# Attention and top-4 experts on one core: rank matmuls later in the turn, work moved behind the first expert pages, scatters in halves

**Profiler page.** How to read it: one execution, slowest core, us unless ns; L and a number is a source line. 1 busy time by engine, 2 the same in 40 slices (tenths; PEclk the granted TensorE clock), 3 DMA queues, 4 the chain that set the end, 5 groups by cost and what they waited for, 6 DMA issues and landing times.

```text
span 381.9 us, 10140 instructions
## 1 busy us (share of the span) xinstructions
PE 330.4 (87%) x2082; PEld 256.6 (67%) x2083; DVE 274.4 (72%) x1050; ACT 264.7 (69%) x737; POOL 213.7 (56%) x269
## 2 busy tenths in 40 slices
PE   0698999499999999999998639999999999999960
PEld 0475666277666677666543228999999988899850
DVE  6479898467888877877735387776665787887774
ACT  1358888388998888887763436777777766677740
POOL 2424222656565656565555532787777666776670
PEclk9989999889999999999986559999999999999985
DMA  8679400216655555541111144666776878887654
GB/s 243 161 196 345 127 9 14 71 59 182 194 178 175 157 182 161 163 169 58 57 58 58 62 131 114 193 195 180 204 207 204 275 231 276 257 242 225 159 145 157
DMA packets 43907, 61.82 MB, mean 162 GB/s; under 512 B 9427, under 2 KB 34398, under 8 KB 43872
## 3 DMA queue, kind: packets, MB, share of 16 engines
q1 hardware_dynamic: 36240, 44.37, 40.6%
q0 software_dynamic: 7632, 17.07, 12.6%
HBM read 35.83 MB, written 27.53 MB: 166 GB/s over the span
## 4 chain that ended last, share of the span: by engine, by line
PE 66%; issue 11%; DVE 9%; POOL 6%; DMA 3%; ACT 3%; SPq 1%; POOLq 0%; DVEq 0%; ACTq 0%
PE ps L655 16%; PE ps L511 7%; PE ps L486 5%; PE ps L649 5%; PE ps L521 5%; PE ps L534 5%; PE ps L676 4%; PE ps L673 3%; PE ps L661 3%; PE ps L674 3%; POOL slots L1239 3%; PE ps L543 2%; PE ps L577 2%; DMA cst<-const 2%; PE ps L558 2%
## 5 line engine op out<-in xcount | busy, mean ns | idle before, releaser
L1285 POOL DMA_INDIRECT results<-probs,dest x95 | 99.5, 1048 | 49.8 <-issue 25.6
L757 DVE TENSOR_REDUCE qrow<-ps 128x4 fp32r<-128x512 f32 x128 | 86.5, 685 | 18.7 <-PE ps L511 18.0
L1239 POOL DMA_INDIRECT slots<-slotrow,pos x64 | 64.2, 1003 | 50.0 <-ACT slotrow L1113 26.9
L1087 ACT ACTIVATE probs<-ps 128x512 f32<-128x512 f32 x128 | 74.8, 598 | 21.5 <-PE ps L521 20.9
L655 PE MATMUL ps<-guw,probs 128*128 (+1 forms) x380 | 77.5, 327 | 0.3 <-ACT probs L1187 0.3
L511 PE MATMUL ps<-scoring 128*128 128x512 f32 x128 | 60.4, 471 | 1.8 <-DVE qrow L757 1.1
L655 PEld LDWEIGHTS ps<-guw,probs 128*128 128x128 f32 x380 | 59.4, 190 | 0.5 <-ACT probs L1187 0.5
L521 PE MATMUL ps<-scoring 128*128 128x512 f32 x128 | 52.4, 412 | 0.0
L486 PEld LDWEIGHTS ps<-identr,qrow 128*128 128x128 f32 x256 | 42.8, 202 | 10.9 <-issue 6.9
L1006 DVE TENSOR_TENSOR probs<-probs,ps 128x96 f32<-128x96 f32 x95 | 24.1, 254 | 33.1 <-ACT probs L1171 30.4
L486 PE MATMUL ps<-identr,qrow 128*128 128x128 f32 x256 | 42.4, 292 | 4.5 <-POOL qrow L1220 3.5
(11 more groups left out here) (123 smaller groups left out, 616.6 us busy)
## 6 DMA issues: line engine op xcount, KB each, us to landing
krows<-slots SPq DMA_DIRECT2D x95, 132.0 KB
qrow<-results SPq DMA_DIRECT2D x15, 512.0 KB, 4.4
guw<-gate_up SPq DMA_DIRECT2D x16, 384.0 KB
slots<-cst SPq DMA_DIRECT2D x4, 1056.0 KB, 11.3
dw<-down SPq DMA_DIRECT2D x8, 384.0 KB
krows<-ctx_k SPq DMA_DIRECT2D x4, 512.0 KB, 4.7
x<-x_in_dram SPq DMA_DIRECT2D x4, 512.0 KB, 5.1
scoring<-krows SPq DMA_DIRECT2D x64, 32.0 KB, 1.9
```

Source lines behind the costliest of these rows:

```text
L757: nc.vector.reduce_max(qrow[:, b.slot, q * QUAD:(q + 1) * QUAD, 3, 0, g], max_ps[u % 2].rearrange("p (j t) -> p j t", t=S), AX).then_inc(m ...
L1087: nc.scalar.activation(probs[:, h, :], exp_ps[h % 2], ACT.Exp, scale=SCALE).then_inc(exp_taken, 1)
L1239: nc.gpsimd.indirect_dma_start(slots, bass.IndirectOffsetOnAxis(pos[:, b.slot, k:k + 1], 0), slotrow[:, b.slot, :], None).then_inc(scatter ...
L1285: nc.gpsimd.indirect_dma_start(results, bass.IndirectOffsetOnAxis(dest[:, t.slot:t.slot + 1], 0), yout[:, t.slot, :], None, bounds_check=N ...
```

**Timings so far.**

- time, median of 3 runs: 383.32 us (383.24 to 383.86)
- profiled execution: 383.76 us, span 381.9 us
- busy share of the span: TensorE 87%, VectorE 72%, ScalarE 69%, GpSimd 56%
- chain that ended last, by engine: TensorE 66%, issue 11%, VectorE 9%, GpSimd 6%, DMA 3%, ScalarE 3%
- scatters of the attention (L1239): 64, 1003 ns each
- stretch 180 to 190 us: TensorE busy 9.36 of 10.00, granted clock 1.00
- stretch 200 to 205 us: TensorE busy 3.11 of 5.00, granted clock 0.78
- stretch 205 to 230 us: TensorE busy 15.19 of 25.00, granted clock 0.50
- stretch 240 to 260 us: TensorE busy 20.00 of 20.00, VectorE 14.59, granted clock 1.00

**Reference program.**

```python
# x (16, 128, 256), ctx (16, 128, 64), router_w (32, 256), gate_w and up_w (32, 96, 256), down_w (32, 256, 96), all float32
x = x + xattn(layernorm(x), ctx, ctx)      # 32 query heads, 8 key heads, head size 8
x = x + ffn(layernorm(x))

def ffn(hidden):
    x = hidden.reshape(-1, 256)            # 2048 rows
    probs = softmax(x @ router_w.T)
    rw, sel = top_k(probs, 4)
    rw = rw / sum(rw, axis=-1)
    for e in range(32):
        w_tok = sum(where(sel == e, rw, 0))
        h = silu(x @ gate_w[e].T) * (x @ up_w[e].T)
        acc += w_tok[:, None] * (h @ down_w[e].T)
    return acc
```

**Modification.**

- TensorE's rank matmuls of a turn move from its step 0 to step 1, and VectorE's two operations on the places from steps 0 and 1 to the end of step 1 and to step 2. VectorE's `ve` of the second norm moves from step 7 to step 6.
- GpSimd issues the first two scatters of a batch in the turn of before, with the add of the attention between them, and the other two at the head of the next turn.
- The four matmuls that carried the first down weights into PSUM are gone; ScalarE and VectorE split all 16 parts from SBUF. Three high parts are made in turn 16, one in turn 17, and twelve behind the exponentials of the routing weights. All low parts are made among the first 32 pages.
- Fillers (`keep_busy`) stand at six steps of turns 16 and 17, and 28 instead of 8 ahead of the first page.
- The first 13 steps of the page table stay ahead of the pages, the others (with their matmul on TensorE) run behind the third page on VectorE, the sums of the routing weights behind the fifth. The table's buffers move from `probs` to free parts of `krows` and `xn`.

```diff
@@ -56,15 +56,15 @@
 UNROLL = 4
 RING = 8
 WEIGHT_STEPS = 8
-DOWN_PARTS, DOWN_BANKS = 16, 4
-DOWN_AT = {(B, 6): range(0, 2), (B + 1, 2): range(2, 4)}
-DOWN_HIGH_AT = {(B, 7): range(0, 2), (B + 1, 6): range(2, 4)}
-DOWN_DONE = 2 * (DOWN_PARTS - DOWN_BANKS)
+DOWN_PARTS = 16
+DOWN_HIGH_AT = {(B, 7): range(0, 3), (B + 1, 2): range(3, 4)}
+BUSY_AT = {(B, 3): 3, (B, 4): 2, (B, 6): 2, (B + 1, 0): 3, (B + 1, 4): 2, (B + 1, 6): 3}
+TABLE_FIRST = 13
 NORMS_AT = {0: 2, UNROLL - 1: 3}
 RESULTS_FROM = FIRST_PAGES + RING + TOP_K
 SUMS_FROM = FIRST_PAGES + 2 * RING
 LAG = 4
-BUSY_FIRST, BUSY_EXPERTS = 16, 8
+BUSY_FIRST, BUSY_EXPERTS = 16, 28
 C_IDENT, C_REACHED, C_ONES, C_IOTA = 0, P, 2 * P, 3 * P
@@ -567,16 +566,6 @@
                 nc.tensor.matmul(rank_ps, ones[0:1, :], hist[0:1, b.one(), :].rearrange("p o e -> p (o e)"),
                                  start=False, stop=True).then_inc(rank_done, 1)
-            def down_weights_raw(k):
-
-                if k == 0:
-                    pe.wait_ge(max_taken, KVH * B)
-                    pe.wait_ge(exp_taken, KVH * B)
-                    pe.wait_ge(weights_in, 16 * (CH + 1) * WEIGHT_STEPS)
-                es = down_part(k)
-                nc.tensor.matmul(down_ps[k], ident[0:I, 0:I], dw[:, es, :].rearrange("p e n -> p (e n)"),
-                                 start=True, stop=True).then_inc(down_raw, 1)
-
             def keep_busy(n, to):
                 for _ in range(n):
@@ -589,9 +578,9 @@
                     if u == 0:
                         do(transpose_sums, b.plus(-1), 0)
                         do(sum_values, b.plus(-1), 1)
-                        do(route_rank, b.plus(-3))
                     if u == 1:
                         do(queries_for_exp, b, 1)
+                        do(route_rank, b.plus(-3))
                     if u == 3:
                         do(queries_for_max, b.plus(2), 0)
                         do(transpose_sums, b.plus(-1), 1)
@@ -605,8 +594,10 @@
                         do(queries_for_max, b.plus(2), 1)
                     if b.k == -1:
                         keep_busy(1, pv_ps)
-                    for k in DOWN_AT.get((b.k, u), ()):
-                        down_weights_raw(k)
+                    if (b.k, u) in BUSY_AT:
+                        if (b.k, u) == (B, 3):
+                            pe.wait_ge(max_taken, KVH * B)
+                        keep_busy(BUSY_AT[(b.k, u)], max_ps[0])
             pe.wait_ge(zeroed_v, 5)
             keep_busy(BUSY_FIRST, pv_ps)
@@ -619,9 +610,7 @@
             pe.wait_ge(sums_copied, NQ * B)
             nc.tensor.matmul(ps[:, 6, :], ones[0:1, :], hist[0:1, 1:B + 1, :].rearrange("p b e -> p (b e)"),
                              start=True, stop=True).then_inc(hist_t, 1)
-            pe.wait_ge(own_v.sem, own_v.at("diag1", zero))
-            nc.tensor.matmul(table_ps, ones, diagonals, start=True, stop=True).then_inc(own_t, 1)
-            keep_busy(BUSY_EXPERTS, qt_ps[0])
+            keep_busy(BUSY_EXPERTS, max_ps[0])
             expert = {k: k for k in range(E)}
@@ -665,7 +654,7 @@
                 pe.wait_ge(hidt_high, t.times(1, 1))
                 if not (t.first and t.k < 2):
                     pe.wait_ge(y_copied, t.times(1, -1))
-                if isinstance(t.p, int) and t.k == 0:
+                if t.first and t.k == 0:
                     pe.wait_ge(own_v.sem, own_v.at("limit", zero))
                 if isinstance(t.p, int) and t.k < FIRST_PAGES:
                     pe.wait_ge(down_low, t.k // 2 + 1)
@@ -685,6 +674,9 @@
             pe.wait_ge(weights_in, 16 * (CH + 1) * WEIGHT_STEPS)
             for k in range(FIRST_PAGES + RING):
                 expert_turn(Idx(0, k, RING))
+                if k == 1:
+                    pe.wait_ge(own_v.sem, own_v.at("diag1", zero))
+                    nc.tensor.matmul(table_ps, ones, diagonals, start=True, stop=True).then_inc(own_t, 1)
             steps_of(pe, FIRST_PAGES + RING, PAGES, expert_turn, RING)
             for k in range(PAGES, PAGES + LAG):
                 expert_turn(Idx(0, k, RING))
@@ -833,8 +825,7 @@
                 dve.wait_ge(down_high, k + 1)
                 es = down_part(k)
-                raw = down_ps[k].rearrange("p (e n) -> p e n", n=H) if k < DOWN_BANKS else dw[:, es, :]
-                nc.vector.tensor_tensor(dwlow[:, es, :], raw, dwhigh[:, es, :].bitcast(F32), ALU.subtract).then_inc(down_low, 1)
+                nc.vector.tensor_tensor(dwlow[:, es, :], dw[:, es, :], dwhigh[:, es, :].bitcast(F32), ALU.subtract).then_inc(down_low, 1)
             def places(b, name):
@@ -867,17 +858,15 @@
                         norm1(1, norm1_v.names[u - KVH])
                     if u == 0:
                         do(norm2, b2, "sq")
-                        do(places, b3, "at")
                     if u == 1:
                         do(norm2, b2, "corr")
                         do(reciprocals, b1, 0)
                         do(norm2, b2, "rstd")
-                        do(places, b3, "pos")
                         do(divide, b1, 0)
                         do(norm2, b2, "shift")
-                        if b.k == B + 1:
-                            down_weights_low(0)
-                            down_weights_low(1)
+                        do(places, b3, "at")
+                    if u == 2:
+                        do(places, b3, "pos")
                     if u == 4:
                         do(reciprocals, b1, 1)
                         do(divide, b1, 1)
@@ -886,9 +875,9 @@
                     if u == 6:
                         do(norm2, b1, "stats")
                         do(norm2, b1, "aggr")
+                        do(norm2, b1, "ve")
                     if u == 7:
                         do(choose, b2, "idx")
-                        do(norm2, b1, "ve")
                         do(choose, b2, "hot")
             high_keys(0)
@@ -914,6 +903,9 @@
                     dve.wait_ge(inc, own_v.at(name, zero))
                 page_end = cst[:, C_PAGE:C_PAGE + 1]
                 places, rests = table_ps[:, 0:MORE], table_ps[:, P:P + MORE]
+                if name == "fixed":
+                    nc.vector.memset(limit[:, 0:FIRST_PAGES], 0.0)
+                    op = nc.vector.tensor_copy(owner[:, 0:FIRST_PAGES], iota)
                 if name == "ceil":
                     dve.wait_ge(hist_t, 1)
                     op = nc.vector.tensor_scalar(bounds[:, 1:B + 1, :], hist_ps, (P + 1) / 2, ROUND, ALU.add, ALU.add)
@@ -964,29 +956,27 @@
                 if name == "owner":
                     w("start")
                     nc.vector.tensor_scalar(rowsi[:, :], begin[:, :], 0.0, None, ALU.max)
-                    nc.vector.tensor_copy(owner[:, 0:FIRST_PAGES], iota)
                     op = nc.vector.tensor_copy(owner[:, FIRST_PAGES:PAGES], owneri[:, :])
                 if name == "limit":
-                    nc.vector.memset(limit[:, 0:FIRST_PAGES], 0.0)
                     op = nc.vector.tensor_scalar(limit[:, FIRST_PAGES:PAGES], limit[:, FIRST_PAGES:PAGES], -OUTSIDE,
                                                  cst[:, C_COVERED:C_COVERED + 1], ALU.mult, ALU.add)
                 op.then_inc(inc, 1)
-            down_weights_low(2)
-            down_weights_low(3)
-            for name in own_v.names:
-                own(name)
-
-
             dve.wait_ge(tops_kept, 2 * B)
             nc.vector.tensor_tensor(wt[:, :, :], tops[:, :, :], tops[:, :, 0:1].broadcast_to([P, B, TOP_K]), ALU.subtract).then_inc(weigh_v.sem, 1)
-            dve.wait_ge(weigh_a, 1)
-            nc.vector.reduce_sum(wsum[:, :], wt[:, :, :], AX).then_inc(weigh_v.sem, 1)
-            dve.wait_ge(weigh_v.sem, 2)
-            nc.vector.reciprocal(wsum[:, :], wsum[:, :]).then_inc(weigh_v.sem, 1)
-            dve.wait_ge(weigh_v.sem, 3)
-            nc.vector.tensor_tensor(wt[:, :, :], wt[:, :, :], wsum[:, :].unsqueeze(2).broadcast_to([P, B, TOP_K]), ALU.mult).then_inc(weigh_v.sem, 1)
-
-            dve.wait_ge(own_v.sem, own_v.at("limit", zero))
+            for name in own_v.names[:TABLE_FIRST]:
+                own(name)
+
+            def weigh():
+
+                dve.wait_ge(weigh_a, 1)
+                nc.vector.reduce_sum(wsum[:, :], wt[:, :, :], AX).then_inc(weigh_v.sem, 1)
+                dve.wait_ge(weigh_v.sem, 2)
+                nc.vector.reciprocal(wsum[:, :], wsum[:, :]).then_inc(weigh_v.sem, 1)
+                dve.wait_ge(weigh_v.sem, 3)
+                nc.vector.tensor_tensor(wt[:, :, :], wt[:, :, :], wsum[:, :].unsqueeze(2).broadcast_to([P, B, TOP_K]),
+                                        ALU.mult).then_inc(weigh_v.sem, 1)
+
+            dve.wait_ge(own_v.sem, own_v.at("fixed", zero))
             def find_rows(t):
@@ -1034,11 +1022,18 @@
                 k = t.k - SUMS_FROM
                 combine(Idx(t.p, k // TOP_K, t.n // TOP_K, UNROLL), k % TOP_K)
                 expert_turn(t)
-            for k in range(DOWN_DONE):
+            for k in range(FIRST_PAGES):
```

(63 more changed lines are left out.)

**After the run.** Run time went down by 2.6%.

The kernel after takes 373.92 us (median of 4, 373.81 to 374.06) beside 383.59 us (383.24 to 384.77) for the kernel before on the same chip: a ratio of 0.9743, 95% interval 0.9721 to 0.9765, or 9.7 us less. The profiled execution has a span of 371.7 us, 10.2 us less than before. Executions more than 1.5% above the fastest of their kernel count as slow, and the ratios leave them out.

The account below looks back on a forecast made before the run. TensorE was taken to bound attention and expert pages, with gains where it stands still: 2.3 plus about 7.5 less 1 is 8.8 us, rounded up to 9.5 for the clock, giving 374.0 us, between 370.0 and 378.5.

Parts of the forecast that it names:

- The fourth turn: Attention's fourth turn: with GpSimd's add after one scatter instead of three, the add and TensorE come about 2.3 us sooner.
- The full turns: Attention turns after the fourth: full on TensorE, so nothing more is won or lost there.
- The way to a slower time that the prediction named: Moved scatters delay GpSimd's low queries 0.7 us in some twelve turns, fillers at half clock: about 385.5 us; slower 0.05.
- The two pairs of down-weight matmuls: Last three turns: pairs of 3.7 us at half clock precede ready rank matmul and transpose; replacing them frees about 1.8 us each.
- perhaps 2 us more: Last three turns: an earlier add, an earlier shift and a higher clock together give perhaps 2 us.
- The last scatter: End of the routing chain: the last scatter, issued at 221.80, moves to about 216.5.
- the first page to start at 222 to 223: Start of the pages: fillers end near the first page's landing, at about 222 to 223 instead of 230.40.
- the forecast's own sum: Last three turns and start of the pages together: about 7.5 us gained.
- the credit to the table: Start of the pages: the page table's 7 us of VectorE work now run beside the scatters and page loads.
- The 28 fillers: Ahead of the first page: 6 us at full clock, about 8 if the first eight run at half.
- The work moved among the pages: VectorE's first pages: rest of the table, weights' sums and low halves of down weights cost 1 us of stalls.

**Why the prediction came out, and which of its steps did not.**

The main cause of the 9.7 us is the order of GpSimd's queue. Before, an add that VectorE waits for, and through it TensorE, stood behind three scatters of 1.27 us each; now it stands behind one, and half of a batch's scatters go out in the next turn. With GpSimd's order put back to the old one the kernel took 388.66 us instead of 373.92, and the new order alone, on the kernel before, brought it from 384.06 to 376.97 us. Both runs move the add and the scatters together; how much each of the two moves is worth was not measured. With the late rank as well, the kernel before took 375.86 us, a ratio of 0.9793: 8.2 of the 9.7 us, of which the late rank has no share that stands out of the noise (0.9782 with the new order alone). Everything else that the change does (down matmuls gone, the split and the table's end among the pages, fillers, VectorE's `ve` one step earlier) was worth 0.9 us when it was alone (383.15 us, ratio 0.9973) and 1.9 us on top of the rest (375.86 to 373.92, on different chips). Alone, it started the first page 3.2 us sooner and then lost 2.5 us among the pages.

The forecast of 374.0 us fits the measured 373.92, but that is partly luck, as its errors cancel:

- The fourth turn was to give 2.3 us by the earlier add, and a little more as the clock stays up. The size is right: 2.9 us by the two timelines, and a granted clock of 0.91 instead of 0.83 between 60 and 80 us. But the prediction put the late rank at nothing here, and in this kernel the gain needs it. From the value matmuls ahead of TensorE's stall to those behind it took 13.13 us before and 10.18 after. In the kernel after with the ranks put back early it took 12.04, and with GpSimd's old order put back 13.60.
- The full turns were to stay as they are. Right for the change as a whole: TensorE is busy for 80.00 of 80.00 us from 80 to 160 us in both kernels, a turn takes 10.3 us. But it needs both parts: with the late rank and the old order a turn took 10.9 us. The way to a slower time that the prediction named, GpSimd's low part of the queries held up by moved scatters, did not come about.
- The two pairs of down-weight matmuls on TensorE were to hold up routing and last scatter by about 1.8 us each. This step failed. With both pairs back on TensorE the last scatter came 20.36 us after the last value matmuls, as against 20.12 without; they ran at full clock there, 1.95 us a pair, and not at half, 3.7 us. In the kernel after, GpSimd's scatters follow one another from 202.38 us on, and the last batch's places, ready at 205.87, wait for them until 208.29. The matmuls were in the chain before, but the next limit lay close behind them: with GpSimd's old order, the whole of the other edits took this stretch from 23.67 us to 21.54 and no further, 2.1 us where 3.6 were forecast for the matmuls.
- The last turns of the attention gave 2.5 us, which the prediction had only as a part of "perhaps 2 us more". From the last of the full turns to the last value matmuls it took 29.92 us before, 27.92 with the new order and the early rank, and 27.39 after: 2.0 us by GpSimd's order, 0.5 by the late rank.
- The last scatter was to be issued at about 216.5 us and the first page to start at 222 to 223, as the table runs beside scatters and loads. The two fit the forecast's own sum (230.40 less 7.5) only without the 2.3 us of the fourth turn, with which they are about 214 and 220. Measured were 212.56 and 217.48, when the page's load had landed. The direction was right, the credit to the table was not: with the whole table ahead of the pages and the fillers ahead of its matmul, the page started at the same time (217.43) and the kernel took 372.56 us. The 28 fillers were to take about 8 us; they took 9.5 and ended at 217.31, just as the load landed.
- The work moved among the pages was to cost 1 us. This term was mis-sized: it cost 3.0 us (12.92 us of lead at the first page, 9.92 at the last scatter of results). 1.5 go before the first scatter of results, by a wait of the first down matmul for the table; with the table ahead of the pages that stretch is as short as before (6.04 us, before 6.07, after 7.58). 0.7 go in the next six pages. 0.6 go up to the 31st page, probably since 16 low halves are made among the pages instead of 12: a page with them took 1.42 us in the kernel before ((262.22 - 245.23) / 12), one without 1.34 ((283.75 - 267.64) / 12).
- So from the end of the full turns to the first page the change gave 9.8 us (12.92 - 2.89, less 0.3 in the full turns) where 7.5 were forecast, and the loss among the pages took the surplus back.

The clock is no main cause, but not nothing: with the old fillers the kernel took 376.07 us, 2.2 us more, nearly all of it from first pages at half clock. The fillers within the last two turns gained nothing up to the last scatter, which came 20.08 us after the last value matmuls without them and 20.12 with them. The granted clock between 200 and 210 us is 0.52 in spite of them, and costs nothing there since GpSimd is the limit.

The late rank is a loss with GpSimd's old order (388.66 against 383.15 us) and a gain of 2.5 us with the new (373.92 against 376.44). 1.9 us of that gain lie in the fourth turn (10.18 against 12.04). But these four kernels all have VectorE's `ve` of the second norm one step earlier. On the kernel before, where `ve` stands late, the late rank made no clear difference on top of the new order (above), and with the old order and the early rank the earlier `ve` made the fourth turn longer, 13.78 us against 13.13. So the late rank may for the most part repair what the earlier `ve` costs; no run put `ve` back alone, and this stays open.

**What to carry to other kernels.**

An engine that is 56% busy can still set the pace by the order of its own queue: look for the operation that others wait for and count what stands ahead of it. When a chain is cut, ask which engine's queue is the next limit before counting the whole of the cut; here GpSimd's scatters took back most of what the down matmuls gave. Work moved off a wait must not land in front of something that is then on the path: a table finished before the data lands is free where it is, and costs 1.5 us behind the first pages.

**What the runs showed of the hardware.**

A scatter from GpSimd has a record of mostly 0.96 us, and back to back they follow every 1.27 us. The data is out later than the record ends: the last scatter's record ends at 213.52, the load that waits for it is issued at 215.17 and the page is used at 217.48, so 4.9 us lie between the issue of the last scatter and the first page, in the kernel after and in the run with the whole table ahead alike. The Trainium skill, in Perfetto Trace Analysis, section "DMA Instruction — SWDGE (GPSIMD)", says that such a record ends when the last of GpSimd's DSPs has made its descriptors, not when the data has moved; this trace agrees, with 1.65 us from the record's end to the next issue. The Trainium skill's GPSIMD Engine Reference, section "8. Key points", names indirect DMAs as a use for which GpSimd is the only option; no run here tried another engine.

The window of 60 to 80 us, with TensorE's stand in the fourth turn, had a mean granted clock of 0.91 where the stand was 2.18 us long and 0.83 where it was 5.26. The length of the stand alone does not decide it: with the new order and the late rank on the kernel before it was 1.98 us long, and the clock was 0.83 as well. Before the first page, a stand of 5.03 us left it at 0.61 over 215 to 220 us, one of 6.13 us at 0.50, and with fillers up to the page it was 1.00 over 214 to 218 us. Two and three fillers in the waits between 200 and 205 us didn't bring it back (0.53).
